# Starting the gathers of a deformable layer after two of seven offset convolutions

## The edit

Two convolutions stand before the first call of positions instead of three, and the transposes of the image stand around the first of them. Convolutions 2 and 3 and the second selection follow before the deformable loop. Convolutions 4, 5 and 6 stand in TensorE's order behind the contractions of taps 0, 1 and 2 of group 0, and the third selection behind that of tap 3; they use PSUM banks 6 and 7, which belong to odd groups. On VectorE the second call of positions stands behind the corner adds of tap 0, the copies of convolutions 4, 5 and 6 behind those of taps 1, 3 and 5, and the third call behind those of tap 6. Group 0 is taken out of the loop on every engine, and the loop runs over groups 1 to 4.

```diff
 CALLS = ((0, 7), (7, 7), (14, 11))
+CONV_BANK = (0, 1, 0, 1, 6, 6, 6)
+SELECT_BANK = (2, 7, 7)
...
-                def group(g, odd, more=True):
+                def group(g, odd, more=True, calls=N_CALL):
...
                         if k == 5 and more:
-                            pool.wait_ge(pos_dve, pos + ((N_CALL - 1) * N_POS + N_IDX))
+                            pool.wait_ge(pos_dve, pos + (calls - 1) * N_POS + N_IDX)
...
                 settle(pool)
+                group(0, 0, calls=2)
                 with pool.Fori(0, NFULL // 2 - 1) as i:
-                    group(i * 2, 0)
                     group(i * 2 + 1, 1)
-                group(NFULL - 2, 0)
+                    group(i * 2 + 2, 0)
...
-                for call in range(N_CALL):
-                    mask(call)
+                mask(b, which, 0)
...
+                def stage_weights(g, odd, calls=N_CALL):
+
+                    act.wait_ge(pos_dve, b * (2 * N_CALL * N_POS) + (which * N_CALL + calls) * N_POS)
...
+                        if k in masks:
+                            mask(b, which, masks[k])
...
                         if k == 4 and more:
-                            stage_weights(g + 1, 1 - odd)
-
-                stage_weights(0, None)
+                            stage_weights(g + 1, 1 - odd, calls)
+
+                stage_weights(0, 0, calls=1)
                 scale0(0, 0, 0)
                 scale0(0, 1, 0)
+                group(0, 0, calls=2, masks={0: 1, 6: 2})
                 with act.Fori(0, NFULL // 2 - 1) as i:
-                    group(i * 2, 0)
                     group(i * 2 + 1, 1)
-                group(NFULL - 2, 0)
+                    group(i * 2 + 2, 0)
...
+            padded = XG[:].rearrange("p c r w -> p c (r w)")
+            origin = (PR - 1) * XW
+
+            def conv(b, which, g):
+
+                if g == 4:
+                    pe.wait_ge(pix_ready, b * (2 * NBANK) + (which + 1) * NBANK)
+                elif g >= 2:
+                    pe.wait_ge(conv_out, b * (2 * NG) + (which * NG + (g if g > 4 else g - 1)))
+                for m in range(TAPS * CH):
+                    k, h = divmod(m, CH)
+                    q = m % 4 * NOP
+                    at = origin + g * GW + k // 3 * XW + k % 3
+                    last = pe.matmul(PS[q:q + NOP, CONV_BANK[g], 0:GW], OW[:, which, h, k * NOP:(k + 1) * NOP],
+                                     padded[:, h, at:at + GW], start=(m < 4), stop=(m >= TAPS * CH - 4))
+                last.then_inc(conv_ready, 1)
+
+            def select(b, which, call):
+
+                first, tiles = CALLS[call]
+                pe.wait_ge(conv_out, b * (2 * NG) + which * NG + min(NG, -(-(first + tiles) * QP // NPIX)))
+                if call == 1:
+                    pe.wait_ge(pix_ready, b * (2 * NBANK) + (which + 1) * NBANK)
+                if call == 2:
+                    pe.wait_ge(om_done, b * (2 * N_CALL) + (which * N_CALL + call))
+                for i in range(tiles):
+                    n = QP if first + i < NQ - 1 else REST
+                    at = (first + i) * QP
+                    last = pe.matmul(PS[0:n, SELECT_BANK[call], i * NOM:(i + 1) * NOM], OMC[:, at:at + n],
+                                     SEL[:], start=True, stop=True)
+                last.then_inc(om_ready, 1)
...
-                def conv(g):
-
-                    if g >= 2:
-                        pe.wait_ge(conv_out, b * (2 * NG) + (which * NG + g - 1))
...
-                    first, tiles = CALLS[call]
-                    pe.wait_ge(conv_out, b * (2 * NG) + which * NG + min(NG, -(-(first + tiles) * QP // NPIX)))
-                    if call >= 2:
-                        pe.wait_ge(om_done, b * (2 * N_CALL) + (which * N_CALL + call - 1))
-                    for i in range(tiles):
...
-                turn(range(0, 4))
-                conv(0)
-                turn(range(4, 8))
-                conv(1)
-                turn(range(8, 12))
-                conv(2)
-                turn(range(12, NBANK))
-                select(0)
-                conv(3)
-                conv(4)
-                select(1)
-                conv(5)
-                conv(6)
-                select(2)
+                turn(range(0, 8))
+                conv(b, which, 0)
+                turn(range(8, NBANK))
+                conv(b, which, 1)
+                select(b, which, 0)
+                conv(b, which, 2)
+                conv(b, which, 3)
+                select(b, which, 1)
...
-                pe.wait_ge(om_done, b * (2 * N_CALL) + (which + 1) * N_CALL)
+                pe.wait_ge(om_done, b * (2 * N_CALL) + (which * N_CALL + 1))
...
+                        if odd:
+                            pe.wait_ge(om_done, b * (2 * N_CALL) + (which + 1) * N_CALL)
...
-                def group(g, odd, more=True):
+                def rest_of_offsets(k):
+
+                    if k < 3:
+                        conv(b, which, 4 + k)
+                    elif k == 3:
+                        select(b, which, 2)
+
+                def group(g, odd, more=True, first=False):
                     for k in range(TAPS):
                         if k + 1 < TAPS:
                             turn(g, k + 1, odd)
@@ -870,12 +879,14 @@
                         else:
                             turn_rest(0)
                         contract(g, k, odd)
+                        if first:
+                            rest_of_offsets(k)
...
                 turn(0, 0, 0)
+                group(0, 0, first=True)
                 with pe.Fori(0, NFULL // 2 - 1) as i:
-                    group(i * 2, 0)
                     group(i * 2 + 1, 1)
-                group(NFULL - 2, 0)
+                    group(i * 2 + 2, 0)
                 group(NFULL - 1, 1, more=False)
...
-                for call in range(N_CALL):
-                    first, tiles = CALLS[call]
-                    for g in range(NG):
-                        if first * QP <= g * NPIX < (first + tiles) * QP:
-                            conv_result(g)
+                def place(call):
                     offsets(call)
                     entries(call)
 
+                return conv_result, place
+
             def deform(b, which):
+                n = gn_index(b, 1 + 2 * which)
+                dve.wait_ge(gn_act, n * 2 + 2)
+                dve.wait_ge(gn_dve, (n + 1) * GN_V)
+                conv_result, place = positions(b, which)
+                conv_result(0)
+                conv_result(1)
+                place(0)
+                conv_result(2)
+                conv_result(3)
+
+                def rest_of_offsets(k):
+
+                    if k == 0:
+                        place(1)
+                    elif k in (1, 3, 5):
+                        conv_result(4 + k // 2)
+                    elif k == 6:
+                        place(2)
...
                 def group(g, odd, first=False):
                     for k in range(TAPS):
                         add_corners(g, k, odd)
-                        if not first:
+                        if first:
+                            rest_of_offsets(k)
+                        else:
...
                 norm(b, 1)
-                positions(b, 0)
                 deform(b, 0)
                 norm(b, 2)
                 dynamic(b)
                 norm(b, 3)
-                positions(b, 1)
                 deform(b, 1)
```

More of the change, by code:

```diff
@@ L528, in involution, with mask @@
                 kernel_out(b * HR + HR - 1, 1)
-            def pixels_out(b, which):
[L532 to L536, removed]
+            def mask(b, which, call):
+                first, n = CALLS[call]
+                act.wait_ge(om_done, b * (2 * N_CALL) + (which * N_CALL + call + 1))
+                act.activation(MASK[:].rearrange("p (t k) -> p t k", k=TAPS)[:, first:first + n],
+                               OM[:, first:first + n, 18:NOM], ACT.Sigmoid).then_inc(mask_ready, 1)
+            def pixels_out(b, which):
                 for j in range(NBANK):
@@ L592, in evacuate, with group @@
                     last.then_inc(sampt_ready, 1)
-                def group(g, odd, more=True):
+                def group(g, odd, more=True, calls=N_CALL, masks={}):
                     for k in range(TAPS):
@@ L758, in involution @@
                 row(b, HR - 1, 1, last=True, turn=False)
+            padded = XG[:].rearrange("p c r w -> p c (r w)")
[25 more added lines that the diff above has]
+                last.then_inc(om_ready, 1)
             def offset_conv(b, which):
-                flat = XG[:].rearrange("p c r w -> p c (r w)")
-                origin = (PR - 1) * XW
                 def turn(banks):
@@ L775, in turn @@
                                 last = pe.transpose(PS[0:n, 4 + j % 4, (u * CH + h) * P:(u * CH + h + 1) * P],
-                                                    flat[:, h, at:at + n], IDENT)
+                                                    padded[:, h, at:at + n], IDENT)
```

(31 more changed lines are left out.)

## What the kernel has to compute

```python
om = conv2d(x, offset_w, stride=1, pad=1) + offset_b      # 27 channels
dy, dx = offsets of the 9 taps                            # 18 of them
mask = sigmoid(om[:, 18:])                                # 9 of them
y0, x0 = floor(base_y + dy), floor(base_x + dx)
sampled = ((1-ay)*(1-ax)) * g(y0, x0) + ((1-ay)*ax) * g(y0, x0+1)
        + (ay*(1-ax)) * g(y0+1, x0) + (ay*ax) * g(y0+1, x0+1)
sampled = sampled * mask
out = einsum("bckhw,ock->bohw", sampled, weight)
x = x + out                                               # layer 3 adds a bias as well
```

## The kernel as it stood

| | kernel before |
|---|---|
| median of three runs | 5484.86 us |
| the profiled execution, its own time | 5507.16 us |
| span of the profile | 5505.4 us |
| TensorE (PE) busy | 4701.7 us, 85% |
| VectorE (DVE) busy | 4464.0 us, 81% |
| GpSimd (POOL) busy | 3422.4 us, 62% |
| ScalarE (ACT) busy | 1824.0 us, 33% |
| gathers by groups (POOL, L400) | x1728, 1904.0 us busy, mean 1102 ns |
| corner adds (DVE, L1178) | x4752, 1932.4 us busy, mean 478 ns |

### Profiler output for the unedited kernel

One profiled execution on the slowest core, in us unless ns is written; L12 is line 12 of the kernel. 1 busy time (PEld: TensorE's weight loads), 2 busy tenths in 40 slices (PEclk: granted clock), 3 DMA queues, 4 the chain that ended last, 5 costly groups with the idle time before them and its releaser, 6 DMA issues.

```text
span 5505.4 us, 86073 instructions
## 1 busy us (share of the span) xinstructions
PE 4701.7 (85%) x26800; PEld 3377.7 (61%) x26800; DVE 4464.0 (81%) x7769; ACT 1824.0 (33%) x4174; POOL 3422.4 (62%) x2585
## 2 busy tenths in 40 slices
PE   6996889788899688978889978897888997889788
PEld 6883458444788344844478834484447883459444
DVE  7995879688799587958779958795878995879587
ACT  1113551255111355025511135402551113550354
POOL 5884763376588475347658847534765875753475
PEclk9998999899899899989989989998998998989899
DMA  1006970599000797059900079705980007960697
GB/s 39 0 0 254 379 293 0 193 390 354 20 0 0 269 380 276 0 209 375 353 20 0 0 272 385 269 0 214 386 343 14 0 10 283 381 251 0 246 386 300
DMA packets 334237, 1038.25 MB, mean 189 GB/s; under 512 B 36441, under 2 KB 104873, under 8 KB 330924
## 3 DMA queue, kind: packets, MB, share of 16 engines
q0 software_dynamic: 254592, 924.96, 44.3%
q1 hardware_dynamic: 79404, 110.44, 5.8%
HBM read 968.08 MB, written 67.19 MB: 188 GB/s over the span
## 4 chain that ended last, share of the span: by engine, by line
issue 25%; DVE 23%; PE 22%; POOL 15%; DMA 10%; ACT 3%; DVEq 1%; POOLq 0%; SPq 0%; ACTq 0%
POOL ARENA L400 13%; PE PS L897 11%; DMA ARENA<-sampling_scratch,IDXS 9%; DVE AB L1045 7%; DVE AB L1178 5%; DVE DW L1045 4%; PE PS L787 3%; PE PS L859 3%; DVE ARENA L1045 2%; PE PS L775 1%; ACT XG L478 1%; PE PS L800 1%; DVE ST L959 1%; ACT AB L573 1%; DMA ARENA<-sampling_scratch,IDX 1%
## 5 line engine op out<-in xcount | busy, mean ns | idle before, releaser
L400 POOL DMA_INDIRECT ARENA<-sampling_scratch,IDXS x1728 | 1904.0, 1102 | 665.3 <-issue 475.2
L1178 DVE SCALAR_TENSOR_TENSOR AB<-ARENA,WS,AB 128x256 f32<-128x256 f32 x4752 | 1932.4, 478 | 454.6 <-ACT AB L576 386.9
L859 PE MATMUL PS<-AB,DW 128*128 128x512 f32 (+1 forms) x4032 | 1756.6, 583 | 374.8 <-ACT AB L591 374.3
L859 PEld LDWEIGHTS PS<-AB,DW 128*128 128x128 f32 x4032 | 744.6, 206 | 1119.9 <-issue 678.1
L573 ACT ACTIVATE AB<-ARENA,WS 128x256 f32<-128x256 f32 x1728 | 781.1, 500 | 1079.4 <-DMA ARENA<-sampling_scratch,IDXS 1076.8
L366 POOL TENSOR_TENSOR LW<-ARENA,AB 118x1792 f32<-118x1792 f32 x112 | 364.2, 3252 | 319.0 <-ACT AB L506 181.8
L837 PEld LDWEIGHTS PS<-SH,AB 128*128 128x128 f32 x2592 | 330.2, 143 | 317.5 <-issue 215.1
L591 ACT ACTIVATE AB<-PS 128x512 f32<-128x512 f32 (+1 forms) x1008 | 481.4, 527 | 129.2 <-PE PS L848 68.2
L837 PE MATMUL PS<-SH,AB 128*128 128x128 f32 x2592 | 437.8, 278 | 91.1 <-DVE AB L1178 91.1
L1045 DVE TENSOR_TENSOR ARENA<-ARENA,PS 118x1792 f32<-118x1792 f32 x224 | 441.2, 2008 | 1.7 <-ACT ARENA L484 1.7
L1045 DVE TENSOR_TENSOR AB<-ARENA,PS 118x1792 f32<-118x1792 f32 x224 | 441.1, 2008 | 0.0
(11 more groups left out here) (112 smaller groups left out, 5877.4 us busy)
## 6 DMA issues: line engine op xcount, KB each, us to landing
sampling_scratch<-ARENA SPq DMA_DIRECT2D x88, 512.0 KB
ARENA<-sampling_scratch,IDXS POOLq DMA_INDIRECT x1728, 6.1
DW<-in_dcn_wt SPq DMA_DIRECT2D x8, 2304.0 KB, 8.5
XC<-in_x SPq DMA_DIRECT2D x28, 448.0 KB, 7.6
out<-XC SPq DMA_DIRECT2D x28, 448.0 KB, 6.4
LW<-in_dyn_wt SPq DMA_DIRECT2D x4, 2304.0 KB, 8.5
sampling_scratch<-ARENA SPq DMA_DIRECT2D x16, 256.0 KB
sampling_scratch<-ARENA SPq DMA_DIRECT2D x8, 384.0 KB
```

The costliest lines, as they stand in the source:

```text
L400: pool.indirect_dma_start(out=QUAD[r][t], out_offset=None, in_=quads, in_offset=bass.IndirectOffsetOnAxis(ap=IDXS[:, odd, t * TAPS + k:t * ...
L859: last = pe.matmul(PS[:, 4 + 2 * odd + oh, 0:n], DW[:, h, k * C + oh * P:k * C + (oh + 1) * P], SAMPT[(odd + k) % 2][h][:, 0:n], start=(k ...
L1178: last = dve.scalar_tensor_tensor(out=acc, in0=QUAD[k % RING][t][:, (c + 1) * C:(c + 2) * C], scalar=WS[:, odd, c + 1, t * TAPS + k:t * TA ...
```

## Timing with the edit

New time over old: 1.0235, so slower.

The changed kernel took 5617.81 us (median of four runs, 5606.43 to 5626.97) against 5487.2 us of the kernel before in the same runs: a ratio of 1.0235, 95% interval 1.0206 to 1.0264. The profiled execution took 5606.43 us, with a span of 5604.5 us against 5505.4.

A forecast was written before the change was run, and what follows sets the result against it. The prediction took gather issue on POOL as the bound: group 0 ending 8 to 9 us earlier in eight stages gives about 65 us, less some 8 us for loading dynamic weights, hence 5,428 us, range 5,385 to 5,472.

The forecast's parts named there:

- the waits for convolutions: VectorE's copies in group 0 wait for convolutions behind contractions: two waits of 8 and 4 us, passed on to POOL.
- Gather issue: On POOL, once the stage runs: 41 gathers in 54 us, about 1.32 us per gather, with DMA engines full.
- The earlier start: Before the first positions: one convolution (4.08 us) less, so gathers start some 3 to 4 us earlier.
- near 470: Start of corner adds on VectorE: when data land, near 470 instead of 490.
- the last call's cost on VectorE: Positions moved into group 0: some 5.7 us on VectorE for the last call, as much for the second.
- The long gather: Start of each stage before: a 9.53 us gather, about 8 over its neighbours, within about 22 us lost.
- The gain itself: Group 0 ends 8 to 9 us earlier, not 22; eight stages give about 65 us.
- The load of the dynamic weights: This load now falls into full DMA and takes back some 8 us of the gain.
- The way to a slower kernel that I named: Group 0: three VectorE stalls of about 16 us, 48 against 25 us saved, near 5,670 us; chance of slower 0.10.

The follow-up runs named there:

- the two kernels with pauses: The changed kernel and the kernel before, each with one more wait between VectorE's corner-add steps in group 0: 1.0222 and 0.9973 of the kernel before.

## Review

### Why the prediction was wrong

The prediction said 5,428 us, 1% faster; the kernel became 2.35% slower. It let group 0 end 8 to 9 us earlier in each layer, with 12 us of waits in it. Measured, the gathers of a layer start some 3 us earlier, but the 48th (tap 2 of group 1) comes 17.4 us later behind the first than it did. The step that failed is the sum of what stops VectorE inside group 0: the waits for convolutions were too small in it, and the waits for masks and the gathers held behind each stop were not there at all.

**Main cause.** Inside group 0 VectorE works in program order, and the moved steps stand where their inputs are not ready: it waits twice a layer for a mask that ScalarE computes only behind a wait for gathered data, and twice for a convolution that TensorE starts only behind the contraction of an earlier tap. In the first layer these waits are 3.74, 6.84, 9.57 and 6.46 us, 26.6 us together where the prediction had 12, and 214.7 us over the eight layers. Through the ring of three taps they stop the issue of gathers, which sets the pace of a layer. With the masks alone placed ahead of ScalarE's waits, the time over that of the kernel before fell from 1.0235 to 1.0057; with convolutions 4 and 5 alone placed earlier on TensorE, to 1.0064; with both, to 0.9949, although the same work stayed in group 0. With all moved work put back ahead of the corner adds it was 0.9992. So neither the amount of work in group 0, nor taking that group out of the loop, nor the order of the transposes made the kernel slower: the places of the moved masks and convolutions did.

**What held.** Gather issue bounds the stage: 40 gathers and one copy of indices in 54 us before and after (the prediction read all 41 as gathers). The earlier start was sized rightly: I said 3 to 4 us, and it was 3.15 us in the first layer. The first corner add came at 470.79, "near 470".

**The waits for convolutions** were seen but counted too small: 8 and 4 us, measured 9.57 and 6.46 in the first layer, and 16.2 for the two in the mean of the eight.

**The masks were not in the sum at all.** The prediction took the last call's cost on VectorE as 5.7 us, from a row in which the mask was ready in time. After, ScalarE reached the third call's mask at 542.12, 10 us after VectorE began on that call's positions, because it first scaled both halves of tap 8 as their data landed. Over the eight layers VectorE waits 85.0 us for masks, and before not at all.

**The long gather was counted on one side only.** The prediction put the 9.53 us gather among the losses that the change removes. It is no fixed cost of the start: such a gather ends 0.8 us behind an unbroken run of corner adds, and after each stop VectorE has a backlog to add in one run. The first layer had one such gather before (9.53 us) and three after (5.17, 5.18, 9.53 us). With short pauses in the adds of group 0 they vanished in all layers, and the 48th gather came 9.2 us sooner. The total time hardly moved (1.0222 instead of 1.0235 of the kernel before): in half of the layers VectorE then stopped some 5 us in the middle of the layer, another gather was held for 9.53 us, and the last gather came 3.2 us later; in the other half the last gather still came 9.5 us sooner.

**The gain itself was too large too.** I placed the end of group 0 some 8 to 9 us earlier, with 12 us of waits in it. With the masks and convolutions placed earlier, and at most 2.3 us left of any such wait, the stretch to the 48th gather was still 84.55 us against 86.19 before, and the kernel was only 0.5% faster. In its first layer POOL idles 4.49 and 4.16 us behind the two calls of positions, and two gathers take 6.03 and 5.97 us; that these take back nearly all that the earlier corner adds win is read from this trace, and no run takes them away alone.

**The load of the dynamic weights,** for which the prediction took back some 8 us, shows no such cost. It falls into four of the eight layers, and in these the 48th gather came 102.5 us behind the first, in the others 104.6 (before: 85.8 and 86.6).

**The way to a slower kernel that I named**, three convolutions that each stall VectorE for about 16 us at half clock, did not come about: convolutions in group 0 took 4.08 to 4.09 us in all layers, and the third one's copy waited for nothing.

### What to carry to other kernels

When work is moved into the idle time of an engine that runs in order, follow each input back to the engine that makes it, and through what that engine has to wait for first; here a 0.28 us activation behind a wait for gathered data cost 6.84 us. Place the producer at least one step earlier than the consumer needs it: the same work in the same group went from 2.35% slower to 0.5% faster by moving two masks and two convolutions a place or two. And when a stall is counted as saved, ask what makes it: one that comes from an engine catching up can return with every new stop.

### What the runs showed of the hardware

A gather issued by POOL while VectorE runs corner adds back to back can be held until the run ends: in the changed kernel 23 of the 46 gathers that start inside a run of 22 or 33 adds end 0.8 us behind it, after up to 5.18 us in runs of 22 and 9.53 us in runs of 33. The other 23 take 0.93 to 1.61 us, and what decides between the two is not shown. When each step of one or two adds waited for the end of the step before (0.46 us an add instead of 0.40), the gather that had taken 9.53 us took 0.94. The adds read two operands in SBUF, and the gather reads its indices there. The Trainium skill, "SBUF — State Buffer", section "Who interferes with whom", says that a VectorE instruction with two SBUF inputs contends with a GpSimd instruction that reads SBUF. The Trainium skill, "SBUF — State Buffer", section "Summary: rules for kernel authors", adds that the second one to issue fully blocks until the first finishes. The traces agree that such a pair can block, with 9.53 us against 0.94; but the Trainium skill speaks of the length of one instruction, and here a gather waited through more than twenty instructions of 0.40 us, while as many others passed within a run. Which access of the gather is blocked, no run here shows.

VectorE stopped for some 5 us without a releaser at the second turn of its loop, in four layers of each of the two kernels with pauses (5.01 us in one). It was not expected. Packets of the instruction queue come around each of these stops, three a layer, and around that place in no other layer or kernel; that they are its cause is not tested.
